# Eight-core attention and expert kernel: output projections tile by tile into four banks

## The chip, the cores and the metric

The kernel runs on the 8 cores of one Trainium2 chip, two sequences a core, with no traffic between cores. The metric is the device time of the slowest core in microseconds (us), median of 3 runs. Cores 0 to 3 are one die, 4 to 7 the other. The engines of a core are TensorE (PE; its weight loads are shown apart as PEld), VectorE (DVE), ScalarE (ACT), GpSimd (POOL) and SyncE (SP).

## What is computed

```python
x = x + attn_a(layernorm(x))   # 16 heads of 64, causal; itself returns its input + heads @ Wo
x = x + ffn(layernorm(x))      # top 2 of 8 experts, 128 -> 128
x = x + attn_b(layernorm(x))   # 16 heads of 8, scores times a decay; heads @ Wo.T + bo
x = x + ffn(layernorm(x))
# x: 16 sequences x 512 tokens x 128, float32
```

## The kernel before

A core holds two sequences, the lanes 0 and 1. The 512 tokens of a lane are four tiles of 128 (TILES), each 128 partitions by 128 features. Each engine has its own hand-written program, and they are tied by counting semaphores. A lane goes through numbered slots: 64 score units of attention A, tail A, head B, 64 score units of attention B, tail B. The function `run` walks the slots and calls for each engine lane 0 at slot t and then lane 1 at slot t - 4, so that lane 1 is four slots behind; each engine keeps that order. Stage 0 is A, stage 1 is B.

In PSUM each lane has four banks of 128 by 512 floats: O and R[0] to R[2]. The R banks hold scores, turned probabilities and, in the tails, expert products; O holds projections, transposes and sums.

What the change touches, by slot k of a tail (both tails have NORM_AT = 6):
- TensorE: `project_a` (L1159) multiplies a tile of the heads by Wo, eight pairs accumulated, one tile in each of the slots 3 to 6 of tail A, all into O. `project_b` (L1228) does four tiles in slot 6 of tail B, into O, and counts once. A float32 matmul that isn't a transpose shows as two instructions in the trace.
- VectorE, slot 6: `first_residual` (L853) or `second_residual` (L907) waits for all four projected tiles and adds O to `resid` as one instruction of 512 columns (L857, L911). Then `deviations` (L698) takes statistics tile by tile (L702), aggregates them (L707) and adds epsilon (L710).
- GpSimd, slot 7: the power -0.5 (L384).
- VectorE, slot 8: `normalise` (L712), one instruction a tile (L716), and one count on `normed_ready` after the fourth.
- TensorE, slot 9: `transpose_input` (L996) waits for that count and transposes the four tiles into O (L1000 in the trace, a line of its loop). ScalarE copies them (L503), VectorE takes the rest of the split (L691).
- TensorE, slot 11 on: `logits` and `expert_half` (L992 to L994 in the trace, a helper's lines).

The heads of stages A and B use `deviations`, `normalise` and `transpose_input` too, on the stage's input. In tail B lane 1's heads are normalised (L880, L883), turned (L1225) and copied (L590) around lane 0's slots 6 to 8.

Of the kernel before, what the change touches and what calls it, by code (L numbers as in the profile page):

```python
# [17 lines left out]
BATCH, SEQ, DIM = 16, 512, 128  # L18
SEQS = BATCH // CORES
P = 128  # L20
TILES = SEQ // P
# [5 lines left out]
A, B = 0, 1  # L27
# [78 lines left out]
def hybrid_kernel(nc, x, wq_t, wk_t, wv, wo, bwq_t, bbq, bwk_t, bbk, bwv_t, bbv, bwo_t, bbo, alpha,  # L106
                  wg, bg, we_t, be, c_ident, c_causal, c_lag, c_head, c_order, out):
    f32, f32r = mybir.dt.float32, mybir.dt.float32r
    ALU, ACT, AX = mybir.AluOpType, mybir.ActivationFunctionType, mybir.AxisListType

    ctx = ExitStack()
    with ctx:
# [9 lines left out]
        def sems(name):  # L122

            return [sem(f"{name}{l}") for l in LANES]
# [17 lines left out]
        wo_sb = sb("wo_sb", [P, PAIRS, DIM])  # L142
# [11 lines left out]
        bwo_sb = sb("bwo_sb", [P, DIM])  # L154
# [30 lines left out]
        heads_a = sbs("heads_a", [P, PAIRS, SEQ])  # L185
# [11 lines left out]
        heads_b_t, raw_b = [t[:, 0, :] for t in qk_f], [t[:, 1, :] for t in qk_f]  # L197
# [4 lines left out]
        R = [[pb(f"R{l}{n}") for n in range(3)] for l in LANES]  # L202
        O = [pb(f"O{l}") for l in LANES]
# [18 lines left out]
        ln_step, rstd_ready, normed_ready = sems("ln_step"), sems("rstd_ready"), sems("normed_ready")  # L222
# [13 lines left out]
        woa_done, resa_ready = sems("woa_done"), sems("resa_ready")  # L236
# [22 lines left out]
        def nth(stage, per, k):  # L259

            return stage * per + k
# [17 lines left out]
            return (k_lo if c % 2 else q_lo)[l][:, c // 2 % 2, :]  # L279


        def product_bank(l, n):
            return R[l][n % len(R[l])]

# [89 lines left out]
        def _(pool):  # L374
# [10 lines left out]

            def first_input(l):

                pool.wait_ge(normed_ready[l], nth(A, 2, 1))
                nc.gpsimd.tensor_tensor(resid[l][:, :, :], stream[l][:, :, :], normed[l][:, :, :], ALU.add).then_inc(x_used[l], 1)

            def second_input(l):

                pool.wait_ge(l_attn_b, 16 * 8)
                pool.wait_ge(normed_ready[l], nth(B, 2, 1))
# [271 lines left out]
        def _(dve):  # L666
# [26 lines left out]
            def split_part(l, c):  # L693

                dve.wait_ge(qa_ready[l], c + 1)
                nc.vector.tensor_tensor(part_lo(l, c), part_bank(l, c)[:, :], part_hi(l, c).bitcast(f32), ALU.subtract).then_inc(qa_split[l], 1)

            def deviations(l, stage, j, src):  # L698

                steps = 2 * 3  # L700
                for i in range(TILES):
                    last = nc.vector.bn_stats(stats[l][:, i, :], src[:, i, :])  # L702
                last.then_inc(ln_step[l], 1)
                dve.wait_ge(ln_step[l], nth(stage, steps, 3 * j + 1))
                hold(dve, dve_passed)
                for i in range(TILES):
                    last = nc.vector.bn_aggr(mean_var[l][:, i, :], stats[l][:, i, :])  # L707
                last.then_inc(ln_step[l], 1)
                dve.wait_ge(ln_step[l], nth(stage, steps, 3 * j + 2))
                nc.vector.tensor_scalar(var_eps[l][:, :], mean_var[l][:, :, 1], EPS, None, ALU.add).then_inc(ln_step[l], 1)  # L710

            def normalise(l, stage, j, src):  # L712

                dve.wait_ge(rstd_ready[l], nth(stage, 2, j + 1))
                for i in range(TILES):
                    last = nc.vector.tensor_scalar(normed[l][:, i, :], src[:, i, :], mean_var[l][:, i, 0:1], rstd[l][:, i:i + 1],  # L716
                                                   ALU.subtract, ALU.mult)
                last.then_inc(normed_ready[l], 1)

            def wide(v):  # L720
                return v.unsqueeze(2).broadcast_to([P, TILES, EXPERTS])
# [130 lines left out]

            def first_residual(l):  # L853

                dve.wait_ge(woa_done[l], TILES)
                dve.wait_ge(x_used[l], 1)
                nc.vector.tensor_tensor(resid[l][:, :, :], resid[l][:, :, :], O[l][:, :].rearrange("p (i d) -> p i d", d=DIM),  # L857
                                        ALU.add).then_inc(resa_ready[l], 1)
                dve.wait_ge(resa_ready[l], 1)

            def split_b(l, n):

# [43 lines left out]

            def second_residual(l):  # L907

                dve.wait_ge(wob_done[l], 1)
                dve.wait_ge(bo_added[l], 1)  # L910
                nc.vector.tensor_tensor(resid[l][:, :, :], resid[l][:, :, :], O[l][:, :].rearrange("p (i d) -> p i d", d=DIM),  # L911
                                        ALU.add).then_inc(resb_ready[l], 1)
                dve.wait_ge(resb_ready[l], 1)

            def mixture(l, stage, k):

# [28 lines left out]
            def tail_a(l, k):  # L945
                if k == NORM_AT[A]:
                    first_residual(l)
                    deviations(l, A, 1, resid[l])
# [16 lines left out]
            def tail_b(l, k):  # L965
                if k == 3:
                    normalise_quad(l, QUADS - 1)
                if k == NORM_AT[B]:
                    second_residual(l)
                    deviations(l, B, 1, resid[l])  # L970
# [7 lines left out]
        def _(pe):  # L978
# [180 lines left out]
            def project_a(l, tiles):  # L1159

                pe.wait_ge(l_wo, 16)
                pe.wait_ge(oa_ready[l], PAIRS)
                for i in tiles:
                    for pair in range(PAIRS):
                        mm = nc.tensor.matmul(O[l][:, P * i:P * i + P], heads_a[l][:, pair, P * i:P * i + P], wo_sb[:, pair, :],  # L1165
                                              start=(pair == 0), stop=(pair == PAIRS - 1))
                mm.then_inc(woa_done[l], 1)

# [59 lines left out]
            def project_b(l):  # L1228

                pe.wait_ge(hbt_ready[l], 1)  # L1230
                for i in range(TILES):
                    mm = nc.tensor.matmul(O[l][:, P * i:P * i + P], heads_b_t[l][:, P * i:P * i + P], bwo_sb[:, :], start=True, stop=True)
                mm.then_inc(wob_done[l], 1)

            def mixture(l, stage, k):

# [101 lines left out]
```

## Time and profile before

| | us |
|---|---|
| median of 3 runs (lowest, highest) | 422.05 (421.52, 422.06) |
| profiled execution | 422.35 |
| its slowest core's span, first to last instruction | 420.3 |
| spans of all cores | 416.6 to 420.3 |
| busy on core 0: PE, PEld | 380.1, 283.0 |
| busy on core 0: DVE, ACT, POOL | 249.4, 266.6, 194.2 |

Times inside the trace count from the first instruction of a core. A row of the timeline gives start, duration, engine, line, operation, what is written and read, the count, and in brackets how long the engine was idle before it and what ended that. The two tails lie at about 190 to 238 us and 374 to 418 us.

### The profile page before, as it was taken

What the parts mean: (1) busy time and instruction counts of PE and PEld (TensorE: products, weight loads), DVE (VectorE), ACT (ScalarE), POOL (GpSimd) and SP (SyncE); (2) the same over time, 40 slices, a digit from 0 to 9 for tenths busy, and PEclk for the clock granted to TensorE, in tenths of its full rate; (3) what the DMA queues carried; (4) which work ended last, traced back from release to release, by engine and by line L of the source; (5) the groups of instructions that cost most, each with busy time, mean ns of one, the idle gap of its engine ahead of it and who ended that gap; (6) DMA issues with size and microseconds to landing.
All of it is one profiled execution on the core that took longest, in us unless ns stands there. A gap on an engine that the chain in (4) does not pass through costs nothing.

```text
span 420.3 us, 9034 instructions; the slowest of 8 cores (416.6 to 420.3 us)
## 1 busy us (share of the span) xinstructions
PE 380.1 (90%) x2868; PEld 283.0 (67%) x2868; DVE 249.4 (59%) x985; ACT 266.6 (63%) x692; POOL 194.2 (46%) x315
## 2 busy tenths in 40 slices
PE   1499998999999999999899748999999999996996
PEld 1366765666666666567888635877877877864885
DVE  1876744544554455420367767876776877734684
ACT  1268987988888888873127422765675665662264
POOL 1623433333343334431000439999798797740000
PEclk9999999999999999999999996999999999998699
DMA  6710000000000000000000037212000000000001
GB/s 161 216 41 2 0 2 1 2 2 0 2 2 1 3 2 0 2 2 0 2 2 0 1 84 165 55 46 56 2 3 2 1 3 1 2 2 2 1 2 50
DMA packets 10990, 9.68 MB, mean 23 GB/s; under 512 B 2336, under 2 KB 8384, under 8 KB 10944
## 3 DMA queue, kind: packets, MB, share of 16 engines
q1 hardware_dynamic: 9600, 8.25, 8.1%
q10 hardware_dynamic: 1344, 0.85, 0.8%
q8 instruction: 24, 0.39, 0.4%
q14 instruction: 22, 0.18, 0.1%
HBM read 4.38 MB, written 0.52 MB: 12 GB/s over the span
## 4 chain that ended last, share of the span: by engine, by line
PE 72%; DVE 8%; issue 8%; ACT 6%; POOL 3%; DMA 2%; SPq 0%; DVEq 0%; POOLq 0%; ACTq 0%
PE R L1214 13%; PE R L1135 8%; PE O L1100 8%; PE R L1203 7%; PE R L1120 7%; PE O L1178 7%; PE O L992 3%; ACT units L555 3%; PE O L1165 3%; PE O L993 2%; PE O L994 2%; DMA tokens<-in 2%; PE O L1030 2%; PE R L992 2%; DVE tokens L716 2%
## 5 line engine op out<-in xcount | busy, mean ns | idle before, releaser
L419 POOL TENSOR_SCALAR units<-units,inverse_sum 128x128 f32<-128x128 f32 (+3 forms) x128 | 66.4, 532 | 105.2 <-DVE inverse_sum L818 104.7
L582 ACT ACTIVATE probs_t<-R 128x512 f32<-128x512 f32 x128 | 75.4, 600 | 52.1 <-PE R L1214 46.5
L901 DVE CUSTOM_DVE_ANT_0 units<-R,decay 128x512 f32<-128x512 f32 x128 | 85.6, 690 | 34.9 <-issue 29.8
L829 DVE CUSTOM_DVE_ANT_0 units<-R,causal 128x128 f32<-128x128 f32 (+3 forms) x128 | 57.9, 485 | 70.2 <-issue 43.4
L428 POOL TENSOR_SCALAR units<-units,max_b 128x512 f32<-128x512 f32 x128 | 87.2, 698 | 16.5 <-DVE max_b L901 16.2
L1214 PE MATMUL R<-ident,units 128*128 128x128 f32 x512 | 77.6, 275 | 1.9 <-DVE max_b L901 1.4
L555 ACT ACTIVATE units<-units,neg_max 128x128 f32<-128x128 f32 (+3 forms) x128 | 73.5, 574 | 5.3 <-DVE neg_max L829 5.2
L1214 PEld LDWEIGHTS R<-ident,units 128*128 128x128 f32 x512 | 63.1, 142 | 12.6 <-issue 4.4
L1203 PE MATMUL R<-k_pad,parts 128*128 128x512 f32 x128 | 62.2, 493 | 4.4 <-POOL k_pad L409 4.3
L547 ACT ACTIVATE probs_t<-R 128x128 f32<-128x128 f32 (+3 forms) x128 | 56.2, 444 | 4.1 <-PE R L1135 4.1
L1135 PE MATMUL R<-ident,units 128*128 128x128 f32 x320 | 50.7, 284 | 3.3 <-DVE neg_max L829 2.1
L1120 PE MATMUL R<-k_pad,parts 64*128 64x384 f32 (+3 forms) x384 | 49.6, 350 | 1.7 <-ACT probs_t L547 1.6
L1135 PEld LDWEIGHTS R<-ident,units 128*128 128x128 f32 x320 | 33.9, 141 | 19.1 <-issue 13.1
L1120 PEld LDWEIGHTS R<-k_pad,parts 64*128 64x128 f32 x384 | 30.8, 187 | 16.7 <-issue 13.1
L384 POOL TENSOR_TENSOR rstd<-var_eps,minus_half 128x4 f32<-128x4 f32 x8 | 8.2, 1026 | 68.4 <-DVE var_eps L710 68.4
L1100 PE MATMUL O<-probs_t,tokens 128*64 128x512 f32 (+3 forms) x256 | 38.0, 439 | 0.0
L1203 PEld LDWEIGHTS R<-k_pad,parts 128*128 128x128 f32 x128 | 24.8, 197 | 10.7 <-issue 9.8
L1178 PE MATMUL O<-probs_t,heads_a 128*32 128x256 f32 x512 | 30.9, 382 | 0.0
L1100 PEld LDWEIGHTS O<-probs_t,tokens 128*64 128x64 f32 x256 | 17.0, 136 | 19.6 <-issue 16.7
L555 ACT ACTIVATION_READ_ACCUMULATOR units<-units,neg_max 128x1 f32 x128 | 26.9, 210 | 0.0
L409 POOL TENSOR_SCALAR k_pad<-parts,head_rows 128x512 fp32r<-128x512 f32 x32 | 22.2, 695 | 6.4 <-DMA parts<-heads_a 6.4
L1178 PEld LDWEIGHTS O<-probs_t,heads_a 128*32 128x32 f32 x512 | 15.0, 109 | 10.9 <-issue 2.7
(135 smaller groups left out, 547.5 us busy)
## 6 DMA issues: line engine op xcount, KB each, us to landing
parts<-heads_a SPq DMA_DIRECT2D x32, 128.0 KB, 2.4
heads_a<-in SPq DMA_DIRECT2D x2, 512.0 KB, 9.5
tokens<-in SPq DMA_DIRECT2D x2, 256.0 KB, 7.0
probs_t<-in ACTq DMA_DIRECT2D x2, 256.0 KB, 6.7
probs_t<-in SPq DMA_DIRECT2D x2, 256.0 KB, 9.3
wo_sb<-in SPq DMA_DIRECT2D x1, 512.0 KB, 12.2
out<-tokens SPq DMA_DIRECT2D x4, 128.0 KB, 1.9
decay<-in SPq DMA_DIRECT2D x1, 448.0 KB, 6.6
```

The costliest lines, as they stand in the source:

```text
L419: nc.gpsimd.tensor_scalar(probs_a[l][:, m % P_SLOTS[A], 0:cols], probs_a[l][:, m % P_SLOTS[A], 0:cols], inverse_sum[l][:, m:m + 1], 1.0, A ...
L428: nc.gpsimd.tensor_scalar(logits_b[l][:, m % P_SLOTS[B], :], logits_b[l][:, m % P_SLOTS[B], :], -1.0, max_b[l][:, m:m + 1], ALU.mult, ALU. ...
L555: nc.scalar.activation(probs_a[l][:, e % P_SLOTS[A], 0:cols], probs_a[l][:, e % P_SLOTS[A], 0:cols], ACT.Exp, scale=-1.0, bias=neg_max[l][ ...
L582: nc.scalar.activation(probs_tb[l][:, t // 2 % PT_SLOTS_B, :, P * (i % 2):P * (i % 2) + P], turned_bank(l, B, t)[:, :].rearrange("p (j q) ...
L829: nc.vector.tensor_tensor_reduce(out=probs_a[l][:, n % P_SLOTS[A], 0:cols], in0=scores_bank(l, n)[:, 0:cols], in1=causal[:, SEQ - cols:SEQ ...
L901: nc.vector.tensor_tensor_reduce(out=logits_b[l][:, e % P_SLOTS[B], :], in0=scores_bank(l, e)[:, :], in1=decay[:, first:first + SEQ], scal ...
L1100: mm = nc.tensor.matmul(O[l][DK * hh:DK * hh + DK, P * j:SEQ], v_a[l][:, j, DK * (h % V_HEADS):DK * (h % V_HEADS) + DK], probs_t[l][:, h % ...
L1120: mm = nc.tensor.matmul(scores_bank(l, n)[:, 0:cols], q[rows, slot, queries], k[rows, slot, 0:cols], start=(which == 0), stop=(which == 2))
L1135: mm = nc.tensor.transpose(turned_bank(l, A, m)[:, P * j:P * j + P], probs_a[l][:, m % P_SLOTS[A], P * j:P * j + P], ident[:, :])
L1178: mm = nc.tensor.matmul(O[l][ROW * hh:ROW * hh + ROW, HALF * half:HALF * half + HALF], v_b[l][:, j, QUAD * g + hh:QUAD * g + hh + 2, :].re ...
L1203: nc.tensor.matmul(scores_bank(l, n)[:, :], q_stack[l][:, g, P * i:P * i + P], k_pad[l][:, (QUAD * g + hh) % K_SLOTS, :], start=True, stop ...
L1214: mm = nc.tensor.transpose(turned_bank(l, B, m)[:, P * j:P * j + P], logits_b[l][:, m % P_SLOTS[B], P * j:P * j + P], ident[:, :])
```

## The change

Tile i of a projection goes to the bank `projected_bank(l, i)`: O for tile 0, R[i - 1] for the others. `project_b` counts after each tile. The residual add is one instruction of 128 columns a tile, each behind a wait for its own tile, and the statistics of a tile stand behind the next tile's add. The rest of `deviations` is a function of its own, `finish_deviations`. `normalise` counts after each tile, and `transpose_input` waits tile by tile; GpSimd's waits on `normed_ready` are for all four tiles as before, with new numbers.

```diff
+        def projected_bank(l, i):
+            return R[l][i - 1] if i else O[l]
...
-                pool.wait_ge(normed_ready[l], nth(A, 2, 1))
+                pool.wait_ge(normed_ready[l], nth(A, 2 * TILES, TILES))
...
             def normalise(l, stage, j, src):
 
                 dve.wait_ge(rstd_ready[l], nth(stage, 2, j + 1))
                 for i in range(TILES):
-                    last = nc.vector.tensor_scalar(normed[l][:, i, :], src[:, i, :], mean_var[l][:, i, 0:1], rstd[l][:, i:i + 1],
-                                                   ALU.subtract, ALU.mult)
-                last.then_inc(normed_ready[l], 1)
+                    nc.vector.tensor_scalar(normed[l][:, i, :], src[:, i, :], mean_var[l][:, i, 0:1], rstd[l][:, i:i + 1],
+                                            ALU.subtract, ALU.mult).then_inc(normed_ready[l], 1)
...
             def first_residual(l):
 
-                dve.wait_ge(woa_done[l], TILES)
                 dve.wait_ge(x_used[l], 1)
-                nc.vector.tensor_tensor(resid[l][:, :, :], resid[l][:, :, :], O[l][:, :].rearrange("p (i d) -> p i d", d=DIM),
-                                        ALU.add).then_inc(resa_ready[l], 1)
-                dve.wait_ge(resa_ready[l], 1)
+                for i in range(TILES):
+                    dve.wait_ge(woa_done[l], i + 1)
+                    nc.vector.tensor_tensor(resid[l][:, i, :], resid[l][:, i, :], projected_bank(l, i)[:, 0:P], ALU.add).then_inc(resa_ready[l], 1)
+                    if i:
+                        dve.wait_ge(resa_ready[l], i)
+                        statistics(l, resid[l], i - 1)
+                dve.wait_ge(resa_ready[l], TILES)
+                statistics(l, resid[l], TILES - 1).then_inc(ln_step[l], 1)
+                finish_deviations(l, A, 1)
...
             def transpose_input(l, stage, j):
 
-                pe.wait_ge(normed_ready[l], nth(stage, 2, j + 1))
                 for i in range(TILES):
+                    pe.wait_ge(normed_ready[l], nth(stage, 2 * TILES, TILES * j + i + 1))
                     mm = nc.tensor.transpose(O[l][:, P * i:P * i + P], normed[l][:, i, :], ident[:, :])
                 mm.then_inc(xt_psum[l], 1)
...
-                mm.then_inc(wob_done[l], 1)
+                    nc.tensor.matmul(projected_bank(l, i)[:, 0:P], heads_b_t[l][:, P * i:P * i + P], bwo_sb[:, :], start=True, stop=True).then_inc(wob_done[l], 1)
```

`second_residual` is changed as `first_residual` is, with `wob_done`, `bo_added` and `resb_ready`.

The order on TensorE in tail A, before. The digits behind a name are the lane, and for an R bank lane and number; a projected tile is eight instructions of L1165:

```order
L1165 MATMUL O0<-wo_sb,heads_a0 128x128 x16
L1100 MATMUL O1<-probs_t1,tokens1 64x512 x2
L1100 MATMUL O1<-probs_t1,tokens1 64x384 x2
L1100 MATMUL O1<-probs_t1,tokens1 64x256 x2
L1100 MATMUL O1<-probs_t1,tokens1 64x128 x2
L1165 MATMUL O0<-wo_sb,heads_a0 128x128 x16
L1165 MATMUL O1<-wo_sb,heads_a1 128x128 x16
L1000 MATMUL O0<-ident,tokens0 128x128 x4
L1165 MATMUL O1<-wo_sb,heads_a1 128x128 x16
```

and after (L1183 is the projection, L1118 the values by probabilities, L1018 the transposes):

```order
L1183 MATMUL O0<-wo_sb,heads_a0 128x128 x8
L1183 MATMUL R00<-wo_sb,heads_a0 128x128 x8
L1118 MATMUL O1<-probs_t1,tokens1 64x512 x2
L1118 MATMUL O1<-probs_t1,tokens1 64x384 x2
L1118 MATMUL O1<-probs_t1,tokens1 64x256 x2
L1118 MATMUL O1<-probs_t1,tokens1 64x128 x2
L1183 MATMUL R01<-wo_sb,heads_a0 128x128 x8
L1183 MATMUL R02<-wo_sb,heads_a0 128x128 x8
L1183 MATMUL O1<-wo_sb,heads_a1 128x128 x8
L1183 MATMUL R10<-wo_sb,heads_a1 128x128 x8
L1018 MATMUL O0<-ident,tokens0 128x128 x4
L1183 MATMUL R11<-wo_sb,heads_a1 128x128 x8
L1183 MATMUL R12<-wo_sb,heads_a1 128x128 x8
```

Nothing has changed its place; the tiles of a lane are now in O and the three R banks.

VectorE, tail A, lane 0, before:

```order
L857 TENSOR_TENSOR resid0<-resid0,O0 128x512
L702 BN_STATS stats0<-resid0 128x6 x4
L707 BN_AGGR mean_var0<-stats0 128x2 x4
L710 TENSOR_SCALAR var_eps0<-mean_var0 128x4
L716 TENSOR_SCALAR tokens0<-resid0,mean_var0,rstd0 128x128 x4
L691 TENSOR_TENSOR parts0<-O0,parts0 128x512
```

and after (L868 the add, L703 the statistics, L718 the aggregation, L727 the normalisation):

```order
L868 TENSOR_TENSOR resid0<-resid0,O0 128x128
L868 TENSOR_TENSOR resid0<-resid0,R00 128x128
L703 BN_STATS stats0<-resid0 128x6
L868 TENSOR_TENSOR resid0<-resid0,R01 128x128
L703 BN_STATS stats0<-resid0 128x6
L868 TENSOR_TENSOR resid0<-resid0,R02 128x128
L703 BN_STATS stats0<-resid0 128x6 x2
L718 BN_AGGR mean_var0<-stats0 128x2 x4
L721 TENSOR_SCALAR var_eps0<-mean_var0 128x4
L727 TENSOR_SCALAR tokens0<-resid0,mean_var0,rstd0 128x128 x4
L694 TENSOR_TENSOR parts0<-O0,parts0 128x512
```

One add has become four, and the statistics stand between them, each behind the add of the tile that follows; the rows of tail B read alike.

## Rows read from the trace of the kernel before

**Rows 1.** cores: span and mean granted clock of a core
```profile
core 0: 420.3 us, clock 0.974
```

**Rows 2.** chain of waits, core 0: start us, duration us, what
```profile
207.94 0.66 PE O L1000 x4
...
387.16 1.11 PE O L1000 x4
```

**Rows 3.** timeline of tail A, core 0: start us, duration us, engine, line
```profile
199.44 7.41 PE L1165 MATMUL O<-wo_sb,heads_a 128*128 128x128 f32 x64
...
203.31 0.69 DVE L857 TENSOR_TENSOR resid<-resid,O 128x512 f32<-128x512 f32 x1 [11.46 <-PE O L1165]
...
204.04 0.87 DVE L702 BATCH_NORM_STATS2 stats<-resid 128x6 f32<-128x128 f32 x4
...
205.05 0.38 DVE L707 BATCH_NORM_AGGREGATE mean_var<-stats 128x2 f32<-128x6 f32 x4
...
206.77 1.11 DVE L716 TENSOR_SCALAR tokens<-resid,mean_var,rstd 128x128 f32<-128x128 f32 x4 [1.14 <-POOL rstd L384]
...
207.94 0.42 PEld L1000 LDWEIGHTS O<-ident,tokens 128*128 128x128 f32 x4 [1.28 <-DVE tokens L716]
...
208.32 3.65 PEld L1165 LDWEIGHTS O<-wo_sb,heads_a 128*128 128x128 f32 x32
...
213.94 0.38 DVE L707 BATCH_NORM_AGGREGATE mean_var<-stats 128x2 f32<-128x6 f32 x4
...
215.68 0.19 PEld L994 LDWEIGHTS R<-we_hi,parts 128*128 128x128 f32 x1
...
216.82 0.42 PEld L1000 LDWEIGHTS O<-ident,tokens 128*128 128x128 f32 x4 [0.95 <-DVE tokens L716]
...
217.20 0.19 PEld L992 LDWEIGHTS R<-we_hi,parts 128*128 128x128 f32 x1
```

**Rows 4.** groups by line and shape: count, busy us, mean ns of one
```profile
L802 DVE TENSOR_TENSOR tokens<-tokens,O 128x256 f32<-128x256 f32 x4 | 1.7, 418 | 5.9 <-PE O L1030 5.9
```

**Rows 5.** timeline of tail B, core 0: lane 1's transposes and the next load
```profile
396.27 0.59 PEld L1000 LDWEIGHTS O<-ident,tokens 128*128 128x128 f32 x4
...
396.83 0.19 PEld L992 LDWEIGHTS R<-we_hi,parts 128*128 128x128 f32 x1
```

**Rows 6.** windows, core 0: start:end, length, busy us of each engine, PEclk
```profile
222.00:238.00 16.00, 14.88 (x105) 13.11 (x103) 13.24 (x59) 10.84 (x39) 2.27 (x3) 1.00 0.00 1
...
385.00:396.00 11.00, 9.95 (x38) 8.77 (x39) 7.12 (x33) 2.39 (x4) 1.96 (x2) 0.54 0.00 1
```

**Rows 7.** timeline of tail B, core 0
```profile
381.33 1.16 PE L1232 MATMUL O<-bwo_sb,probs_t 128*128 128x128 f32 x8
...
384.27 0.38 DVE L707 BATCH_NORM_AGGREGATE mean_var<-stats 128x2 f32<-128x6 f32 x4
...
385.58 0.71 PEld L1225 LDWEIGHTS R<-ident,tokens 128*128 128x128 f32 x4 [2.89 <-DVE tokens L883]
...
385.99 1.11 DVE L716 TENSOR_SCALAR tokens<-resid,mean_var,rstd 128x128 f32<-128x128 f32 x4 [0.46 <-POOL rstd L384]
...
387.16 0.71 PEld L1000 LDWEIGHTS O<-ident,tokens 128*128 128x128 f32 x4 [0.86 <-DVE tokens L716]
...
387.86 1.83 PEld L1232 LDWEIGHTS O<-bwo_sb,probs_t 128*128 128x128 f32 x8
```

**Rows 8.** TensorE's timeline: core 0's lane-1 transposes, core 7's turned heads and transposes
```profile
396.50 0.60 PE L1000 MATMUL O<-ident,tokens 128*128 128x128 f32 x4
...
383.71 0.66 PE L1225 MATMUL R<-ident,tokens 128*128 128x128 f32 x4 [2.65 <-DVE tokens L883]
...
392.76 0.66 PE L1000 MATMUL O<-ident,tokens 128*128 128x128 f32 x4 [0.39 <-DVE tokens L716]
```

**Rows 9.** timeline of head B, core 0
```profile
241.74 1.57 DVE L716 TENSOR_SCALAR tokens<-tokens,mean_var,rstd 128x128 f32<-128x128 f32 x4 [1.14 <-POOL rstd L384]
...
243.24 0.42 DVE L864 CAST heads_a<-probs_t 128x512 fp32r<-128x512 f32 x1
```

More of the change, by code:

```diff
@@ L393, in second_input @@
                 pool.wait_ge(l_attn_b, 16 * 8)
-                pool.wait_ge(normed_ready[l], nth(B, 2, 1))
+                pool.wait_ge(normed_ready[l], nth(B, 2 * TILES, TILES))
                 nc.gpsimd.tensor_tensor(resid[l][:, :, :], stream[l][:, :, :], bo_sb[:, :].unsqueeze(1).broadcast_to([P, TILES, DIM]),
@@ L696, in split_part, with statistics, finish_deviations @@
                 nc.vector.tensor_tensor(part_lo(l, c), part_bank(l, c)[:, :], part_hi(l, c).bitcast(f32), ALU.subtract).then_inc(qa_split[l], 1)
+            def statistics(l, src, i):
+                return nc.vector.bn_stats(stats[l][:, i, :], src[:, i, :])
             def deviations(l, stage, j, src):
+                for i in range(TILES):
+                    last = statistics(l, src, i)
+                last.then_inc(ln_step[l], 1)
+                finish_deviations(l, stage, j)
+            def finish_deviations(l, stage, j):
                 steps = 2 * 3
-                for i in range(TILES):
-                    last = nc.vector.bn_stats(stats[l][:, i, :], src[:, i, :])
-                last.then_inc(ln_step[l], 1)
                 dve.wait_ge(ln_step[l], nth(stage, steps, 3 * j + 1))
@@ L853, in first_residual @@
             def first_residual(l):
-                dve.wait_ge(woa_done[l], TILES)
                 dve.wait_ge(x_used[l], 1)
-                nc.vector.tensor_tensor(resid[l][:, :, :], resid[l][:, :, :], O[l][:, :].rearrange("p (i d) -> p i d", d=DIM),
-                                        ALU.add).then_inc(resa_ready[l], 1)
-                dve.wait_ge(resa_ready[l], 1)
+                for i in range(TILES):
+                    dve.wait_ge(woa_done[l], i + 1)
[6 more added lines that the diff above has]
+                finish_deviations(l, A, 1)
             def split_b(l, n):
@@ L907, in second_residual @@
             def second_residual(l):
-                dve.wait_ge(wob_done[l], 1)
                 dve.wait_ge(bo_added[l], 1)
-                nc.vector.tensor_tensor(resid[l][:, :, :], resid[l][:, :, :], O[l][:, :].rearrange("p (i d) -> p i d", d=DIM),
-                                        ALU.add).then_inc(resb_ready[l], 1)
-                dve.wait_ge(resb_ready[l], 1)
+                for i in range(TILES):
+                    dve.wait_ge(wob_done[l], i + 1)
+                    nc.vector.tensor_tensor(resid[l][:, i, :], resid[l][:, i, :], projected_bank(l, i)[:, 0:P], ALU.add).then_inc(resb_ready[l], 1)
+                    if i:
+                        dve.wait_ge(resb_ready[l], i)
+                        statistics(l, resid[l], i - 1)
+                dve.wait_ge(resb_ready[l], TILES)
+                statistics(l, resid[l], TILES - 1).then_inc(ln_step[l], 1)
+                finish_deviations(l, B, 1)
             def mixture(l, stage, k):
@@ L947, in tail_a @@
                     first_residual(l)
-                    deviations(l, A, 1, resid[l])
                 if k == NORM_AT[A] + 2:
@@ L969, in tail_b @@
                     second_residual(l)
-                    deviations(l, B, 1, resid[l])
                 if k == NORM_AT[B] + 2:
@@ L1164, in project_a @@
                     for pair in range(PAIRS):
-                        mm = nc.tensor.matmul(O[l][:, P * i:P * i + P], heads_a[l][:, pair, P * i:P * i + P], wo_sb[:, pair, :],
+                        mm = nc.tensor.matmul(projected_bank(l, i)[:, 0:P], heads_a[l][:, pair, P * i:P * i + P], wo_sb[:, pair, :],
                                               start=(pair == 0), stop=(pair == PAIRS - 1))
@@ L1231, in project_b @@
                 for i in range(TILES):
-                    mm = nc.tensor.matmul(O[l][:, P * i:P * i + P], heads_b_t[l][:, P * i:P * i + P], bwo_sb[:, :], start=True, stop=True)
-                mm.then_inc(wob_done[l], 1)
+                    nc.tensor.matmul(projected_bank(l, i)[:, 0:P], heads_b_t[l][:, P * i:P * i + P], bwo_sb[:, :], start=True, stop=True).then_inc(wob_done[l], 1)
             def mixture(l, stage, k):
```

## The prediction

> **What bounds the kernel now.** I read four views. First the cores [rows 1]: the slowest spans 420.3 us, and the profiled execution took 422.35 us, so 2.05 us lie outside the span; the median of the runs shown is 422.05. The sum below is made against the span, and what it gives is taken off the median. Then the chain of waits [rows 2]: in both tails it goes through the transposes of the normalised residual (L1000), so what delays them delays the end. Then the timeline of each tail. TensorE takes its instructions in program order, the lanes' slots interleaved; in a tail it has nothing to do ahead of a transpose that waits, and everything later on it waits too.
>
> Tail A [rows 3]. The weight loads (PEld) show when TensorE may go on. Lane 0's last projection matmul is followed by the add at 203.31, the four statistics, the aggregation at 205.05, the power on GpSimd, four normalisations (1.11 us) from 206.77; the first transpose starts at 207.94, after 1.28 us without a weight load, and lane 1's projection goes on at 208.32. Lane 1 repeats this: aggregation at 213.94, a weight load at 215.68, the transpose at 216.82 (0.95 us without one), the next expert product at 217.20.
>
> Tail B [rows 7]. Lane 0's projection starts at 381.33, aggregation 384.27, normalisation 385.99, transposes 387.16, and lane 1's projection at 387.86. Lane 1's heads are turned at 385.58 after 2.89 us of idle, because VectorE handles them behind lane 0's residual.
>
> **Tail A, lane 0.** The add of 512 columns takes 0.69 us and one of 256 columns 0.42 [rows 3, 4]: 1.05 ns a column and 0.15 fixed, so one of 128 columns, which the trace lacks, takes 0.28. The statistics are 0.87 for four, 0.22 each [rows 3]. Three tiles of the four are projected before the last; their adds and two statistics fit in between, since a projected tile costs TensorE 7.41/4 = 1.85 us of time on its engine [rows 3], where 64 instructions are two tiles of each lane, and VectorE needs 0.50. After the last matmul there remain one add and two statistics, 0.28 + 0.44 = 0.72, where 0.69 + 0.87 stood, with the same gap of 0.14 before the aggregation: it moves from 205.05 to 204.2, 0.85 us. From there the steps are as before, and normalisation starts at 205.92. With tiles released one by one TensorE, free by 206.7, turns three of them while the fourth is being normalised (0.28 each); the fourth is released at 207.03, its load starts at 207.09 and takes a fourth of 0.42, 0.10. Lane 1's projection then resumes at 207.2 in place of 208.32: **1.1 us**.
>
> **Tail A, lane 1.** Its last projected tile comes 1.1 us sooner and its chain is 0.85 shorter: aggregation at 213.94 − 1.95 = 212.0, and by lane 0's spacing (206.77 − 205.05 = 1.72) normalisation from 213.7 to 214.8. TensorE comes to these transposes when its last expert product is loaded, 215.87 − 1.1 = 214.8. The wait is gone. What a pass over four transposes costs without a wait is in [rows 5]: 0.56 from the first load to the next product's. So that product is loaded at 215.87 − 1.1 + 0.56 = 215.3 in place of 217.20, 1.87 in all: **0.75 us more**. Queued behind lane 0's first gate instructions, VectorE still finishes in time, as these too come with TensorE. What is late next is TensorE itself, 14.9 of 16 us busy in the stretch that follows [rows 6], so I let the whole shift through.
>
> Bounds of tail A: if splitting gave nothing on VectorE and only the tile-wise release counted, lane 0 would win about 0.3 (0.42 − 0.10 of loads) and lane 1 up to 0.75 of its wait, 1.0 together; above 1.9 there is no wait left.
>
> **Tail B.** Here a tile is projected in 1.16/4 = 0.29 us [rows 7] and VectorE is the slower side: four adds and four statistics are 4 × 0.28 + 4 × 0.22 = 2.0 us. They start when the first tile is there, 381.33 + 0.45 = 381.8 (the end of the whole, 382.5, less three tiles of 0.25 of spacing), and end at 383.8; with the 0.14 gap aggregation is at 383.9, not 384.27: 0.35. Ends: at a spacing of 0.28 for the statistics too it is 0.1; below, −0.2, if every wait added 0.04 to each of the eight. Lane 1's heads, queued on VectorE behind this, come 0.35 sooner, so TensorE is free for lane 0's transposes by 386.3 − 0.35 = 385.95, just when the first tile is released (normalisation from 385.64). The fourth is released at 386.75, and one load at half clock (0.71/4 = 0.18) ends the pass: 387.0 in place of 387.86, **0.85 us**; at full clock the transposes cost 0.42 for four and it is 0.67. Lane 1's second residual waits for lane 0's split of x before and after, and its transposes had no wait on this core, so it brings nothing more. The whole of tail B: 0.5 to 0.9, taken as 0.8.
>
> **What costs nothing.** All transposes of a normalised input are now tile-wise, at the two heads too. Head A: VectorE is the bound there (splits of weights follow), zero. Head B: lane 0's split of q and k starts at 243.24, behind lane 1's normalisation, which starts at 241.74 [rows 9], both on VectorE; transposes that end 0.35 sooner change nothing: zero, at best 0.35. GpSimd's waits count four times as many increments and end on the same instruction. No instruction of GpSimd, ScalarE or the queues moves. VectorE has 12 more adds in all; the extra 4 × (3 × 0.15) = 1.8 us lie in idle time except in tail B's lane 0, where they are in the sum.
>
> The rows show adds of 512 and 256 columns with 0.15 us fixed in each, and statistics that follow each other at 0.22. Against this change speaks the Trainium skill, page VectorE: DVE Perf Modes, sections The DRAIN you can't avoid and Rules for kernel authors: an instruction doesn't start until the pipe of the last is empty, so one should lower the count of operations, not of semaphores, and a semaphore costs nothing extra. By that flush tail B's residual would gain 0.1 and not 0.35; the trace's spacing of statistics is closer than a lone one's 0.28, so the rows decide. Also the page TensorE: Matmul & The Clock Gate, section The cost: per-tile semaphore tail, gives about 26 ns for each increment at a matmul's end; an estimate from that page is 0.08 us for three more increments in a projection of tail B, and no row here shows it.
>
> **The sum.** 1.87 + 0.8 = 2.65 us. Span 420.3 − 2.65 = 417.65; the profiled execution would be 419.7; from the median, 422.05 − 2.65 = **419.4 us**.
>
> **Rivals.**
> 1. Half the gain (chance 0.16). Small operations on VectorE cost more than their spacing says, or lane 1's wait in tail A isn't won because a chain on VectorE takes the place of TensorE. For it: an instruction's own duration is longer than its spacing everywhere. Against: 0.95 us of idle and 0.85 + 0.3 of shortened chain. Taking the lower bounds, 1.0 + 0.5 = 1.5: 420.5.
> 2. The gain of tail A is lost before tail B (0.08): something that doesn't shift with the two lanes ends last between 217 and 252 us. Nothing of the kind is in the view: no transfer is waited for until the heads' stacking, which starts from VectorE's split. It would leave tail B's 0.8: 421.25, a difference within 0.2%.
> 3. The clock. TensorE's granted clock is 1.00 from 222 to 238 us and 0.54 from 385 to 396 [rows 6]: nearly all of that stretch runs at 1.2 GHz in place of 2.4, after the idle time ahead of 385.6. Its work from turning lane 1's heads (385.58) to lane 1's transposes (396.50) takes 10.92 us [rows 7, 8]; core 7 does the same in 9.05 (383.71 to 392.76) and turns the heads in 0.66 us, at full clock, where core 0's next four transposes take 1.11 [rows 2]. Where the lower level falls is thus worth 1.9 us and is not set by the code alone. Better (0.06): the slowest core gets core 7's stretch, 419.4 − 1.9 = 417.5. Slower (0.04): the earlier start makes the stretch at 1.2 GHz longer. Each us of TensorE's work there costs 0.5, so what sets core 0 apart from core 7 is 1.87/0.5 = 3.7 us of it, and to lose the 2.65 and 0.84 more takes 7 us further, twice that; say 8, which gives 419.4 + 4 = 423.4. Against this: the idle times get shorter everywhere and none is added.
>
> That the change doesn't do what it says is excluded by the order of instructions: the adds and statistics alternate, and each tile has its own bank.
>
> **How the numbers follow.** A difference under 0.2%, 0.84 us, can't be told from none. Forecast (gain 2.0 to 3.2) 0.66; half the gain 0.16; lost 0.08; clock better 0.06; clock worse 0.04. Faster 0.66 + 0.16 + 0.06 = 0.88, same 0.08, slower 0.04. The range takes the forecast and most of rival 1, 418.2 to 420.9, and leaves out rivals 2 and both sides of 3.
>
> **What would show it.** Tail A: the aggregation of lane 0 0.85 us after the last add's start or sooner, not 1.74; TensorE's idle before lane 0's transposes near 0.1 us and none before lane 1's; from lane 0's last projection tile to lane 1's first product after its transposes 1.9 us less. Tail B: eight alternating operations spaced 0.28 and 0.22; 2.9 us of idle before lane 1's heads down to 2.5. The stretch between the tails, 217 to 381, as long as before. The prediction is wrong if the eight operations take over 2.4 us, if a wait of the same length appears before lane 1's transposes, or if the stretch between the tails grows.

## The result and the profile after

The changed kernel takes 420.16 us (median of 5 runs, 419.92 to 420.45) and the kernel before 422.05 (median of 5). The ratio is 0.9961, 95% interval 0.9946 to 0.9976: faster by 1.65 us, with 1.0 to 2.3 as the interval (the two medians lie 1.89 apart). The forecast was 419.4 us and a gain of 2.65. The sign is as forecast and the time lies within the range; the size was forecast 1.4 times (by the medians) to 1.6 times (by the ratio) too large, and the experiments show which term that was. In some executions, of the kernel before among them, the cores of one die run at a mean clock of 0.81 to 0.94 and take 430 to 466 us; these are left out of every ratio.

The cores of the profiled execution after (span, and mean granted clock of TensorE), for [rows 1]:

```profile
core 0: 418.4 us, clock 0.971
core 1: 418.0 us, clock 0.967
core 2: 412.7 us, clock 0.983
core 3: 417.1 us, clock 0.975
core 4: 414.1 us, clock 0.983
core 5: 413.3 us, clock 0.983
core 6: 417.6 us, clock 0.974
core 7: 413.1 us, clock 0.983
```

Before, all cores lay between 416.6 and 420.3. Now four are at 412.7 to 414.1 and four at 417.1 to 418.4, and the slow ones have the lower clock. The metric is the slowest.

**Tail A.** The timeline of core 0 after, the rows that answer to [rows 3]. L1183 is the projection, L868 the add, L703 the statistics, L718 the aggregation, L727 the normalisation, L1018 the transposes, L1010 to L1012 the products:

```profile
198.83 3.65 PEld L1183 LDWEIGHTS R<-wo_sb,heads_a 128*128 128x128 f32 x32 [0.17 <-issue]
...
202.71 0.29 DVE L868 TENSOR_TENSOR resid<-resid,R 128x128 f32<-128x128 f32 x1 [1.29 <-PE R L1183]
202.91 0.48 DVE L703 BATCH_NORM_STATS2 stats<-resid 128x6 f32<-128x128 f32 x2
203.54 0.38 DVE L718 BATCH_NORM_AGGREGATE mean_var<-stats 128x2 f32<-128x6 f32 x4
...
205.27 1.11 DVE L727 TENSOR_SCALAR tokens<-resid,mean_var,rstd 128x128 f32<-128x128 f32 x4 [1.14 <-POOL rstd L387]
205.97 0.60 PEld L1018 LDWEIGHTS O<-ident,tokens 128*128 128x128 f32 x4
...
206.51 3.65 PEld L1183 LDWEIGHTS R<-wo_sb,heads_a 128*128 128x128 f32 x32
...
211.21 0.38 DVE L718 BATCH_NORM_AGGREGATE mean_var<-stats 128x2 f32<-128x6 f32 x4
...
213.85 0.19 PEld L1012 LDWEIGHTS R<-we_hi,parts 128*128 128x128 f32 x1
...
214.09 0.58 PEld L1018 LDWEIGHTS O<-ident,tokens 128*128 128x128 f32 x4
...
214.64 0.19 PEld L1010 LDWEIGHTS R<-we_hi,parts 128*128 128x128 f32 x1
```

Neither group of transposes waits any more: their first loads carry no bracket, so the profile shows no idle time of the weight loads ahead of them. (The four loads of lane 0 take 0.60 us where they took 0.42, as they start while VectorE is still normalising.) From the last add's start to the aggregation it is 0.83 us; it was 1.74. From lane 0's third projected tile (198.83; 199.44 before) to the product behind lane 1's transposes (214.64; 217.20) it is 15.81 us and was 17.76: 1.95 less, with 1.87 forecast. Of this 1.20 is won up to lane 1's next projected tile (7.68 after, 8.88 before; 1.1 forecast) and 0.75 behind it, as forecast. On all eight cores the stretch from the first projection to the transposed gates (L1037 before, L1055 after) is 28.11 to 28.13 us and was 30.08 to 30.11.

**Tail B.** Core 0 after, for [rows 7] (L1250 the projection, L927 the add, L1243 the turning of the heads):

```profile
379.23 0.49 PE L1250 MATMUL O<-bwo_sb,probs_t 128*128 128x128 f32 x2
...
379.83 0.29 DVE L927 TENSOR_TENSOR resid<-resid,O 128x128 f32<-128x128 f32 x1 [3.11 <-PE O L1250]
380.04 0.28 DVE L927 TENSOR_TENSOR resid<-resid,R 128x128 f32<-128x128 f32 x1
...
380.23 0.29 DVE L703 BATCH_NORM_STATS2 stats<-resid 128x6 f32<-128x128 f32 x1
380.44 0.27 DVE L927 TENSOR_TENSOR resid<-resid,R 128x128 f32<-128x128 f32 x1
...
381.01 0.48 DVE L703 BATCH_NORM_STATS2 stats<-resid 128x6 f32<-128x128 f32 x2
381.64 0.38 DVE L718 BATCH_NORM_AGGREGATE mean_var<-stats 128x2 f32<-128x6 f32 x4
...
382.95 0.42 PEld L1243 LDWEIGHTS R<-ident,tokens 128*128 128x128 f32 x4 [2.36 <-DVE tokens L898]
```

Each operation lasts 0.27 to 0.29 us but starts 0.20 after the last, so the eight take 1.7 us and not 2.0. From the projection's start to the aggregation it is 2.41 us and was 2.94, and the idle time ahead of lane 1's heads is 2.36 and was 2.89. Up to lane 1's projection tail B gains more than its forecast 0.85: it starts 5.46 us after lane 0's (384.69 − 379.23) and started 6.74 after it (388.07 − 381.33). TensorE's row of lane 1's projection before:

```profile
388.07 1.92 PE L1232 MATMUL O<-bwo_sb,probs_t 128*128 128x128 f32 x8
```

And then it is given back. TensorE after, core 0, then core 7: the turned heads of lane 1, its projection's first and other instructions, its transposes (for [rows 8]):

```profile
382.95 0.66 PE L1243 MATMUL R<-ident,tokens 128*128 128x128 f32 x4 [2.13 <-DVE tokens L898]
...
384.69 0.53 PE L1250 MATMUL O<-bwo_sb,probs_t 128*128 128x128 f32 x2
385.01 1.49 PE L1250 MATMUL R<-bwo_sb,probs_t 128*128 128x128 f32 x6
...
394.18 1.02 PE L1018 MATMUL O<-ident,tokens 128*128 128x128 f32 x4
```

```profile
381.23 0.66 PE L1243 MATMUL R<-ident,tokens 128*128 128x128 f32 x4 [2.13 <-DVE tokens L898]
...
383.08 0.64 PE L1250 MATMUL O<-bwo_sb,probs_t 128*128 128x128 f32 x2
383.50 1.49 PE L1250 MATMUL R<-bwo_sb,probs_t 128*128 128x128 f32 x6
...
389.26 0.60 PE L1018 MATMUL O<-ident,tokens 128*128 128x128 f32 x4
```

The same instructions between lane 1's projection and its transposes take 9.49 us on core 0 and 6.18 on core 7. Before, core 0 took 8.43. The granted clock tells why. Windows of TensorE after (start:end, length, busy us, PEclk, DMA share, GB/s), first core 0, then core 7:

```profile
382.00:384.00 2.00, 0.90 (x5) 1.00 0.00 0
384.00:386.00 2.00, 2.00 (x11) 0.70 0.00 0
...
392.00:394.00 2.00, 2.00 (x6) 0.50 0.00 0
394.00:396.00 2.00, 2.00 (x10) 0.74 0.00 0
```

```profile
382.00:384.00 2.00, 1.96 (x9) 0.50 0.00 0
384.00:386.00 2.00, 2.00 (x14) 0.66 0.00 0
386.00:388.00 2.00, 2.00 (x12) 1.00 0.02 4
```

Core 0 before, the same view:

```profile
384.00:386.00 2.00, 0.42 (x2) 0.74 0.00 0
386.00:388.00 2.00, 1.53 (x8) 0.50 0.00 0
...
394.00:396.00 2.00, 2.00 (x7) 0.70 0.00 0
```

The windows left out read 0.50 too. A row with 0.70 has 0.30/0.50 of its 2 us at 1.2 GHz. So core 0 after spends 1.2 + 8 + 1.0 = 10.2 us there, core 7 about 3.4, and core 0 before 1.0 + 8 + 1.2 = 10.2 as well. The long stretch is as long as it was. Before, it began while TensorE idled, and 1.1 us of it were idle (0.62 up to 385.58, 0.47 in the window from 386). After, TensorE is busy all through it. Idle time that stood at 1.2 GHz cost nothing extra; the work that takes its place is done at half speed, and more full-speed work than before is pushed into the stretch.

**Where core 0's span went.** Core 0 is the slowest in both profiled executions, and its span falls by 1.87 us (420.30 to 418.43). By the starts of the first projection of tail A, the first transposed gates and lane 0's last turned quad (defined below), 0.60 lies ahead of tail A, 1.97 is tail A, 0.47 is lost between the tails (153.87 to 154.34 us) and 0.23 in tail B (42.89 to 43.11). The 0.60 is luck of one execution: on average the cores start tail A at 192.4 us before and at 192.3 after, with 191.1 to 193.5 as the spread in both. Between the tails TensorE's clock is lower after, too. Core 0, from 246 to 260 us, before and then after:

```profile
246.00:260.00 14.00, 8.18 (x31) 0.76 0.67 151
```

```profile
246.00:260.00 14.00, 9.66 (x34) 0.63 0.79 179
```

That is 6.8 us at 1.2 GHz before, as on all cores but core 6, which has 10.2, and 10.2 after, on all eight. It costs little: from the gates to the last quad six of the eight cores take between 0.2 us less and 0.2 us more than before, the two others 0.3 and 0.47 more.

### The profile page after: what moved, and what is told of

The parts are those of the page before. It is cut to its first block, busy times and chain, and to the rows that moved or that the text cites. A ratio compares the mean times of both kernels' runs of the same rounds, so it can differ in the third digit from the quotient of the medians.

```text
span 418.4 us, 9046 instructions; the slowest of 8 cores (412.7 to 418.4 us)
## 1 busy us (share of the span) xinstructions
PE 383.4 (92%) x2868; PEld 284.9 (68%) x2868; DVE 250.3 (60%) x997; ACT 266.8 (64%) x692; POOL 195.3 (47%) x315
## 4 chain that ended last, share of the span: by engine, by line
PE 74%; issue 7%; ACT 7%; DVE 6%; DMA 2%; POOL 2%; SPq 0%; DVEq 0%; ACTq 0%; POOLq 0%
PE R L1232 13%; PE R L1153 8%; PE O L1118 8%; PE R L1221 7%; PE R L1138 7%; PE O L1196 7%; ACT units L558 3%; PE O L1010 3%; PE R L1183 3%; PE O L1011 3%; PE O L1012 3%; PE R L1010 2%; DMA tokens<-in 2%; PE O L1048 2%; PE R L1011 2%
## 5 line engine op out<-in xcount | busy, mean ns | idle before, releaser
L1118 PE MATMUL O<-probs_t,tokens 128*64 128x512 f32 (+3 forms) x256 | 38.0, 439 | 0.0
L1118 PEld LDWEIGHTS O<-probs_t,tokens 128*64 128x64 f32 x256 | 17.0, 136 | 19.6 <-issue 16.7
## 6 DMA issues: line engine op xcount, KB each, us to landing
wo_sb<-in SPq DMA_DIRECT2D x1, 512.0 KB, 10.2
```

The source lines that it names most:

```text
L1118: mm = nc.tensor.matmul(O[l][DK * hh:DK * hh + DK, P * j:SEQ], v_a[l][:, j, DK * (h % V_HEADS):DK * (h % V_HEADS) + DK], probs_t[l][:, h % ...
```

## The experiments

All ratios are to the kernel before on the same chip. "Tail B" below is, for a core, the time from the start of lane 0's last turned quad (377.42 on core 0 before, the first instruction on `ident` and `probs_t` there) to its last instruction: 42.88 us on core 0 before.

**Tail A alone.** Tail B undone, adds and statistics included; two of the pieces that differ from the changed kernel:

```diff
-                    pe.wait_ge(normed_ready[l], nth(stage, 2 * TILES, TILES * j + i + 1))
+                    pe.wait_ge(normed_ready[l], nth(stage, 2 * TILES, TILES * j + (TILES if stage == B else i + 1)))
...
-                    nc.tensor.matmul(projected_bank(l, i)[:, 0:P], heads_b_t[l][:, P * i:P * i + P], bwo_sb[:, :], start=True, stop=True).then_inc(wob_done[l], 1)
+                    mm = nc.tensor.matmul(O[l][:, P * i:P * i + P], heads_b_t[l][:, P * i:P * i + P], bwo_sb[:, :], start=True, stop=True)
+                mm.then_inc(wob_done[l], 1)
```

> Stage A alone: its projection goes to four banks, adds and statistics run by tile, transposes of stage A wait by tile; stage B is as before. Theory C (the mechanism of both tails works, but in tail B the slowest core gives most of it back to a longer stretch at 1.2 GHz): the whole gain of the change on the slowest core, 1.6 to 2.0 us less than before. From the first transposed gates of tail A back to the first projection 28.1 us on every core, as after. Rival V (tail B is worth as much as was forecast, 0.8, and tail A less): 1.1 us less. Rival N (the difference is spread over the program): about 1 us less and tail A's stretch over 28.5 us.

Measured: ratio 0.9958 (0.9944 to 0.9973), 1.8 us less. The stretch of tail A is 28.10 to 28.12 us. Tail A alone brings as much as the whole change. Its tail B, whose code is that of the kernel before, takes 40.7 to 41.1 us on four cores and 43.3 to 43.6 on the others.

**Tail B alone**, tail A undone in the same way.

> Stage B alone, stage A as before. Theory C: lane 1's heads are turned 0.5 us sooner after lane 0's last quad and lane 1's projection 1.3 us sooner, on every core; the time moves by -0.8 to +0.3 us, because the slowest core's stretch at 1.2 GHz then lasts longer. Rival V: 0.8 us less, on the slowest core too. Rival D (VectorE's twelve extra operations take back what the earlier start brings): no sooner turning of lane 1's heads, time within 0.2.

Measured: ratio 1.0003 (0.9992 to 1.0015), no gain. Yet lane 1's heads are turned 7.65 us after lane 0's last quad, 8.17 before, on every core. Tail B takes 39.0 to 39.2 us on five cores, shorter than any core before (41.1 to 43.2), and 43.0 to 43.1 on the three others. The twelve runs of this kernel say the same without a trace: the mean of all cores' spans is 416.7 us and that of the kernel before 418.3 (21 runs), but the slowest core of a run is at 419.9 on average in both. Core 0 (left alone) and core 1 of this kernel, lane 1's projection and transposes on TensorE:

```profile
385.96 0.39 PE L1246 MATMUL O<-bwo_sb,probs_t 128*128 128x128 f32 x2
...
391.84 0.38 PE L1014 MATMUL O<-ident,tokens 128*128 128x128 f32 x2
```

```profile
383.86 0.64 PE L1246 MATMUL O<-bwo_sb,probs_t 128*128 128x128 f32 x2
...
393.39 0.75 PE L1014 MATMUL O<-ident,tokens 128*128 128x128 f32 x4
```

5.88 us against 9.53, for the same instructions after the same 2.13 us of idle. VectorE's extra operations (rival D) are ruled out: where the clock holds, tail B is shorter.

**Split alone**: the transposes wait for all four tiles.

```diff
-                    pe.wait_ge(normed_ready[l], nth(stage, 2 * TILES, TILES * j + i + 1))
+                    pe.wait_ge(normed_ready[l], nth(stage, 2 * TILES, TILES * j + TILES))
```

> Four banks and adds and statistics by tile in both tails, but each transpose waits for all four normalised tiles. From the sum: tail A loses the tile-wise release of lane 0, 0.3 us, and at most 0.3 before lane 1; its stretch from the first projection to the transposed gates 28.4 to 28.8 us. Time 1.0 to 1.6 us less than before. If the release carried most of it, the stretch would be over 29.3 us and the time under 0.7 less.

Measured: ratio 0.9950 (0.9937 to 0.9963), 2.1 us less, more than the 1.0 to 1.6 expected; the interval overlaps the changed kernel's, so the release shows no gain in the time of the slowest core. Tail A's stretch is 28.42 to 28.46 us: the split is worth 1.65 of its 1.98. Tail B takes 40.4 us on three cores and 43.0 to 43.1 on five.

**Release alone**: one bank, adds of 512 columns, tile-wise release. The adds of tail A against the changed kernel (tail B's and the projections go back likewise):

```diff
-                for i in range(TILES):
-                    dve.wait_ge(woa_done[l], i + 1)
-                    nc.vector.tensor_tensor(resid[l][:, i, :], resid[l][:, i, :], projected_bank(l, i)[:, 0:P], ALU.add).then_inc(resa_ready[l], 1)
...
+                nc.vector.tensor_tensor(resid[l][:, :, :], resid[l][:, :, :], O[l][:, :].rearrange("p (i d) -> p i d", d=DIM),
+                                        ALU.add).then_inc(resa_ready[l], 1)
```

> Old projections into one bank, old adds of 512 columns, but normalised tiles released one by one. From the sum: 0.3 us for each lane in tail A and 0.3 to 0.4 in tail B; stretch of tail A 29.4 us (30.1 before, 28.1 after). Time 0.6 to 1.0 us less, of which the slowest core may give back tail B's part. If splitting were worth nothing, this kernel would equal the changed one, 1.6 to 2.0 less.

Measured: ratio 0.9991 (0.9977 to 1.0005). Tail A's stretch is 29.44 to 29.46 us, 0.64 less than before, as the sum has it; the time moves less than the expected 0.6, and not clear of nothing. Tail B is 39.9 to 40.1 us on six cores, 41.1 and 43.5 on the last two.

**Extra matmuls against the idle time.** If the clock is the cause, TensorE must be kept at work. In tail B, ahead of lane 1's turned heads, eight matmuls of 512 columns are added whose results nobody uses:

```diff
+            def fill(n):
+
+                for _ in range(n):
+                    nc.tensor.matmul(R[1][2][:, :], wqk_hi[:, 0, 0, :], we_hi[:, 0:SEQ], start=True, stop=True)
...
                 if k == 4:
+                    if l == LANES[-1]:
+                        fill(8)
                     turn_heads_b(l)
```

> The changed kernel with eight extra 512-column matmuls on TensorE ahead of lane 1's turned heads in tail B, where it idles 2.13 us; their results, in a bank that is free, are used by nobody. Eight at the 0.23 us spacing of the expert products are 1.9 us, so they fit in the idle time. Theory C (the long stretch at 1.2 GHz after this idle time takes tail B's gain): no core has its 9.5 us from lane 1's projection to its transposes any more, all have 5.9 to 6.3 or less, tail B takes 39.5 us or less on every core instead of up to 43.1, and the time falls by 2 to 3.5 us from the changed kernel's, to 417 to 418. Rival D (VectorE's extra operations): nothing changes, 420.2. Rival N (the clock falls at times that idle time has nothing to do with): long and short cores as before, 420.

Measured: 418.22 us, ratio 0.9911 (0.9898 to 0.9924), 1.9 us under the changed kernel. No core has 9.5 us from lane 1's projection to its transposes: seven have 5.9 to 7.5 and one 8.6. Tail B takes 39.3 us on one core, 40.6 to 40.8 on six, 42.2 on one. So the clock was it, but the 39.5 expected of every core was too much, and the time missed the 417 to 418 by 0.2: a stretch at 1.2 GHz still comes on seven cores, later. On core 0 (TensorE's windows) it is 3.4 us long, in the middle of expert products:

```profile
386.00:388.00 2.00, 2.00 (x14) 0.81 0.00 0
388.00:390.00 2.00, 2.00 (x6) 0.50 0.02 4
390.00:392.00 2.00, 2.00 (x10) 0.84 0.00 0
```

The same in the kernel before:

> The kernel before with the same eight extra matmuls ahead of lane 1's turned heads (idle there 2.66 us). Theory C: tail B takes 40.5 us or less on all cores instead of up to 43.2, and the time falls by 2 to 3 us, to 419 to 420. The distance to the changed kernel with the fill is then the change without the clock: 1.95 for tail A and 0.8 for tail B, 2.7 us. Rival D: 2.0 or less between the two.

Measured: 420.25 us, ratio 0.9959 (0.9946 to 0.9973). Eight useless matmuls bring the kernel before as much as the whole change does. Tail B takes 40.1 to 40.2 us on six cores and 41.5 on two. The distance between the two filled kernels is 2.0 us, not 2.7. That is also what rival D says (tail A alone), so this pair does not decide; the changed one still had its later stretch on seven cores, the one before on two, and the fully filled pair below removes both.

With sixteen more ahead of attention B's first score unit (`fill(16)` for lane 0 at n == 0), and with these alone:

> As the first, and sixteen more matmuls of the same kind on TensorE ahead of the first score unit of attention B, where it idles over 4 us for the stacked keys; 16 x 0.23 = 3.7 us fit. The granted clock is 0.67 to 0.71 in the 10 us that follow. Theory C: that stretch goes too, from the first transposed gates to the last quad falls from 153.7 to 154.5 us to about 152.5, and the time by 1 us more than with the first alone. If the stretch is hidden behind transfers, the time stays.

> The changed kernel with the sixteen extra matmuls ahead of attention B alone. Theory C: about 1 us less than the changed kernel at most, and tail B still with long cores (43 us) and short ones (39.5); it tells how much of the third kernel belongs to which place. If the transfer of the keys hides the clock there, 420.2.

Measured: 417.58 us, ratio 0.9891 (0.9876 to 0.9907), and 419.55 us, 0.9935 (0.9923 to 0.9947). From the transposed gates to lane 0's last quad six cores of the first of these take 152.6 to 153.0 us (153.75 to 154.35 after) and two 153.75 and 153.85. The half clock after the heads' transfers is worth about 1 us of this stretch on most cores. In the time it is 0.6 by the medians in both pairs (418.22 to 417.58, 420.16 to 419.55), of the 1 us expected; the first pair's intervals overlap and the second's just touch. The fourth kernel again has tail B at 39.3 to 43.1 us.

**All longer idle times of tail B filled.** After: nine ahead of lane 1's heads, two behind lane 1's projection, and the sixteen; before: eleven, three ahead of lane 0's transposes, two, and sixteen.

```diff
+            def fill(n, bank=R[1][2]):
+
+                for _ in range(n):
+                    nc.tensor.matmul(bank[:, :], wqk_hi[:, 0, 0, :], we_hi[:, 0:SEQ], start=True, stop=True)
...
+                    if l == LANES[-1]:
+                        fill(9)
                     turn_heads_b(l)
...
                     project_b(l)
+                    if l == LANES[-1]:
+                        fill(2, R[0][2])
```

> The changed kernel with extra matmuls in each longer idle time of TensorE in tail B (nine ahead of lane 1's turned heads, two behind lane 1's projection) and sixteen ahead of attention B. Theory C: no long stretch at 1.2 GHz is left in tail B, all cores take 39.0 to 39.6 us from the last quad to the end (40.6 with eight matmuls in one place), and the time is 416 to 417. If it stays at 417.6 the eight matmuls did all there was to do, and the cores' 40.6 have another cause.

> The kernel before, filled the same way to its own idle times (eleven, three ahead of lane 0's transposes, two, and sixteen). Theory C: 40.1 us from the last quad to the end on all cores, 154.2 us less stretch between the tails, and a distance of 2.6 to 3.0 us to the filled changed kernel: 1.95 of tail A and 0.8 to 1.0 of tail B, which is the change without the clock. Rival D: 2.0 us, tail A alone.

Measured: 416.32 us, ratio 0.9872 (0.9848 to 0.9895), the lowest median of all, with an interval that meets neither the changed kernel's nor that of the filled kernel before; and the latter 419.59 us, 0.9951 (0.9934 to 0.9967). Core 0 after, TensorE's windows (those left out read 1.00 too):

```profile
384.00:386.00 2.00, 1.85 (x15) 1.00 0.00 0
...
392.00:394.00 2.00, 2.00 (x15) 1.00 0.00 0
```

Tail B takes 39.3 to 39.4 us on all eight cores after and 40.1 to 40.4 before, with no stretch at 1.2 GHz in either until the last 1.3 us. With the clock held, tail B is thus worth 0.9 us (0.8 forecast) and tail A 1.98; their sum, 2.9, agrees with the 3.3 us between the two medians within the intervals.

**Half the filling**, `fill(4)`:

> The changed kernel with four extra matmuls in place of eight ahead of lane 1's turned heads (0.9 of 2.13 us filled). Theory C: some cores still take the long stretch (42 to 43 us from the last quad to the end), fewer than without; time between 418.2 and 420.2. If the idle time's length didn't matter but some work within it, it would be as with eight, 418.2.

Measured: 420.19 us, ratio 0.9959 (0.9944 to 0.9975), the changed kernel's own. Tail B is 43.0 to 43.1 us on four cores, 40.6 on one and 39.3 to 39.4 on three, which have no stretch at 1.2 GHz until near its end. Four matmuls leave enough cores in the long stretch, and the slowest core sets the time. Fewer long cores were expected; there are four, where the changed kernel has three.

| kernel | ratio | tail A, us | tail B, us (cores) |
|---|---|---|---|
| before | 1 | 30.1 | 41.1 to 41.5 (4), 42.9 to 43.2 (4) |
| changed | 0.9961 | 28.1 | 39.4 to 39.6 (4), 41.6 (1), 42.7 to 43.1 (3) |
| A alone | 0.9958 | 28.1 | 40.7 to 41.1 (4), 43.3 to 43.6 (4) |
| B alone | 1.0003 | 30.1 | 39.0 to 39.2 (5), 43.0 to 43.1 (3) |
| changed, fully filled | 0.9872 | 28.1 | 39.3 to 39.4 (8) |
| before, fully filled | 0.9951 | 30.1 | 40.1 to 40.4 (8) |

The granted clock of every core gives the lengths behind the first two rows. In both kernels the long cores spend 10.2 us of tail B at 1.2 GHz, the short ones 3.4, and the one at 41.6 spends 6.8. By their means, short and long cores take 41.3 and 43.1 us before and 39.5 and 43.0 after: the same 6.8 us more of half clock cost 1.8 us before and cost 3.5 now. On the short cores the change wins 1.8 us, and on the long ones, which set the time, 0.1.

## Why the prediction was right, and where it was too high

- **Tail A, lane 0 (1.1) and lane 1 (0.75):** right; 1.95 measured for 1.87, no wait is left, and the shift goes through to tail B, but for 0.3 and 0.47 us on two cores. The two halves are sized right as well: without the release 28.45 us, without the split 29.45.
- **Tail B (0.8):** the mechanism held and the term on the slowest core did not. The eight operations run at 0.20 us spacing, faster than the 0.28 and 0.22 used, and 1.3 us are won up to lane 1's projection. On a core where the clock holds, 0.9 us remain to the end. But I carried a sum made on core 0's trace, with its stretch at 1.2 GHz, over to an earlier start as if less idle time at half clock were time won. That step failed: tail B alone measured 1.0003. A core with the long stretch takes 42.7 to 43.1 us with the change and 42.9 to 43.2 without, and work done at half speed has taken the place of idle time inside a stretch of the same 10.2 us.
- **How much of that is the start of the stretch** is only in part known. Counted from lane 0's last quad, the long stretch starts at 7.5 to 7.9 us in the kernel before, at 8.5 to 9.0 with tail A alone, where the code of tail B is the same, and at 8.6 to 9.5 in the changed kernel. Where it starts later, the same code takes longer: 42.9 to 43.2 us before, 43.3 to 43.6 with tail A alone. At a like start (8.63 in the changed kernel, 8.54 and 8.79 with tail A alone) the changed tail B takes 42.7 us and the old one 43.4 and 43.5, so there the change does win about 0.7. The later start takes it back. One profiled execution of each kernel can't tell whether the change causes that.
- **"Nothing more from lane 1", heads at zero, the stretch between the tails:** nearly right. No wait came up before lane 1's transposes. Between the tails core 0 took 0.47 us more than before, and the prediction named a longer stretch there as a sign of being wrong; the other cores lie between 0.2 us less and 0.3 more.
- **The rivals:** the case that was given 0.66, a gain of 2.0 to 3.2 us, did not come true (1.65, or 1.89 by the medians). The range held the measured time because it was drawn to take in most of rival 1 as well. "Half the gain" (420.5) is nearest in size to 420.16, but not for its reason, small operations on VectorE: that a gain of its size came is luck. The clock rival had the place. It was weighed as a lottery that a core wins or loses whole, and not as something that takes back what is gained next to it. Its price of 0.5 us for each us at 1.2 GHz didn't fit the kernel before: core 7 spends 3.4 us there and core 0 10.2, and the 6.8 us between them made 1.87 (0.27 each); after the change it is 3.5/6.8 = 0.51. Its argument that idle times only get shorter didn't help: with 2.13 us of idle, in place of 2.66, the long stretch still comes on three cores of eight (four before), and one such core sets the metric. In each of the changed kernel's five runs four to six cores have a mean clock of 0.976 or less, as the four cores with 6.8 or 10.2 us have in the profiled one.
- **The flush on VectorE.** Operations of 0.28 us start every 0.20 here, so none waits for the one before it to end. The prediction quoted half of what the Trainium skill says (VectorE: DVE Perf Modes, The DRAIN you can't avoid): next to the rule that an instruction waits for the pipe to empty, that section says that a next instruction that is not held starts earlier. This trace agrees with the second half, and the prediction's choice of the rows was right.
- **The increments at a projection's end** can't be seen: lane 0's projection on core 0 lasts 1.15 us with four increments (379.23, to the end of the row at 379.55 after, 0.83 long) and lasted 1.16 with one, though the ends of matmuls are modelled in a profile. The 26 ns an increment that the Trainium skill gives (TensorE: Matmul & The Clock Gate, The cost: per-tile semaphore tail) are fitted to small matmuls packed side by side into the array; the 0.08 us, an estimate from that page, was carried over to four whole ones in a row.

What stays open: why one core gets 10.2 us at 1.2 GHz, others 6.8 or 3.4 and, in the kernel with tail B alone, some none, with the same code and the same idle time, what sets where a stretch starts, and why one can begin among expert products when the idle time ahead of it was mostly filled. The runs show how often, not what decides it. The mean of all cores' spans moves by 1.6 us with tail B alone, but only by 0.3 when tail B is added to tail A (416.1 to 415.9); that isn't explained either. The cores also reach tail A up to 3 us apart (191.1 to 194.1 us in the fully filled kernel), which is now the larger part of their difference; it wasn't studied.

## What to carry to other kernels

Where idle time borders on a stretch at half clock, read what a saved wait is worth on cores with and without that stretch before adding it up: on the core that sets the time it may be nothing, while a wait with full clock around it, as in tail A here, came back whole. A chain of adds and statistics between two engines was worth cutting by tile even though it adds instructions: most of tail A's pieces ran while TensorE was still at the next tile (1.85 us each), and in tail B, where they didn't, eight pieces still cost only 0.20 us each. And a handful of unused matmuls in an idle time that can't be removed was worth as much here as the restructuring next to it; eight did it, and four didn't.

## What was not expected

- Eight useless matmuls in 2.66 us of idle time of the kernel before give 0.9959, the changed kernel has 0.9961. In the changed kernel four of them give nothing (0.9959), eight 0.9911.
- The stretch at 1.2 GHz in tail B comes in three lengths here, 3.4, 6.8 and 10.2 us, though TensorE is busy in 2.00 of 2.00 us in most of its windows; it doesn't end soon after work resumes on every core.
- The same 6.8 us more at 1.2 GHz cost 1.8 us in the kernel before and 3.5 in the changed one.
- An add of 128 columns from PSUM lasts 0.28 us as forecast, but starts 0.20 us after the one before, waits for semaphores included.
